# Router logits from extra columns of two projections, and the second router's two layer norms in one

**Profiler page.** One profiled execution on the slowest core, in us unless ns is written; L12 is line 12 of the kernel. 1 busy time (PEld: TensorE's weight loads), 2 busy tenths in 40 slices (PEclk: granted clock), 3 DMA queues, 4 the chain that ended last, 5 costly groups with the idle time before them and its releaser, 6 DMA issues.

```text
span 1266.0 us, 19443 instructions
## 1 busy us (share of the span) xinstructions
PE 1027.7 (81%) x6690; PEld 835.5 (66%) x6691; DVE 543.3 (43%) x957; ACT 293.3 (23%) x704; POOL 353.0 (28%) x417
## 2 busy tenths in 40 slices
PE   7996178888369999999945999945529999999992
PEld 5673166777359999999943323214519999999982
DVE  3938887895610000000025999998460000000004
ACT  3350210101102111121115200001404433434431
POOL 4050589900013333333332200000302333333320
PEclk8978599889579999999986999977559999999995
DMA  3039600008554545445530844408624554544535
GB/s 129 1 73 143 109 1 1 1 1 353 244 192 185 185 170 193 176 174 195 170 149 1 178 90 90 90 0 347 260 98 160 186 185 170 193 176 174 195 100 203
DMA packets 32562, 181.67 MB, mean 144 GB/s; under 512 B 6689, under 2 KB 8865, under 8 KB 19489
## 3 DMA queue, kind: packets, MB, share of 16 engines
q1 hardware_dynamic: 24456, 154.98, 36.7%
q0 software_dynamic: 7920, 25.70, 6.2%
q10 hardware_dynamic: 144, 0.44, 0.1%
HBM read 58.53 MB, written 16.52 MB: 59 GB/s over the span
## 4 chain that ended last, share of the span: by engine, by line
PE 59%; DVE 24%; POOL 8%; DMA 4%; ACT 2%; issue 2%; SPq 0%; DVEq 0%; POOLq 0%; ACTq 0%
PE PS L1366 22%; PE PS L1377 21%; DVE arena L1171 12%; POOL shared L459 3%; POOL blocks L462 3%; PE PS L1290 2%; PE PS L1329 2%; DVE tokens L1130 2%; PE PS L1227 2%; DVE stats L968 1%; PE PS L1357 1%; PE PS L1220 1%; PE PS L1313 1%; PE PS L1250 1%; DMA blocks<-th_d,cur_g 1%
## 5 line engine op out<-in xcount | busy, mean ns | idle before, releaser
L1366 PEld LDWEIGHTS PS<-blocks,tokens 128*128 128x128 f32 x2496 | 296.0, 195 | 8.8 <-issue 2.0
L1366 PE MATMUL PS<-blocks,tokens 128*128 128x128 f32 x2496 | 297.0, 278 | 3.7 <-ACT blocks L686 1.9
L1377 PE MATMUL PS<-arena,blocks 128*128 x1248 | 282.6, 380 | 1.8 <-DVE blocks L1115 0.9
L1377 PEld LDWEIGHTS PS<-arena,blocks 128*128 128x128 f32 x1248 | 231.1, 190 | 30.7 <-issue 2.6
L1171 DVE SCALAR_TENSOR_TENSOR arena<-arena,shared 128x480 f32<-128x480 f32 (+12 forms) x240 | 153.6, 711 | 0.0
L1290 PE MATMUL PS<-ctab,tokens 128*128 128x128 f32 x800 | 109.2, 292 | 36.6 <-ACT tokens L611 22.0
L1113 DVE COPY blocks<-PS 128x256 f32<-128x256 f32 x39 | 16.6, 424 | 281.1 <-PE PS L1377 281.1
L1115 DVE TENSOR_TENSOR blocks<-PS,tokens 128x256 f32<-128x256 f32 x39 | 16.6, 425 | 279.6 <-PE PS L1377 279.6
L1290 PEld LDWEIGHTS PS<-ctab,tokens 128*128 128x128 f32 x800 | 95.0, 150 | 51.2 <-DVE tokens L903 37.9
L903 DVE TENSOR_TENSOR tokens<-arena,PS 128x1024 f32<-128x1024 f32 x96 | 109.6, 1211 | 9.0 <-ACT PS L605 5.9
L489 POOL DMA_INDIRECT y_d<-blocks,cur_s x78 | 78.1, 1001 | 60.7 <-POOL cur_s L505 59.1
(11 more groups left out here) (198 smaller groups left out, 1038.8 us busy)
## 6 DMA issues: line engine op xcount, KB each, us to landing
tokens<-arena SPq DMA_DIRECT2D x78, 1024.0 KB, 4.7
arena<-in_ex SPq DMA_DIRECT2D x16, 2048.0 KB, 24.1
arena<-arena SPq DMA_DIRECT2D x80, 171.0 KB, 3.8
arena<-y_d SPq DMA_DIRECT2D x16, 512.0 KB, 7.4
arena<-arena SPq DMA_DIRECT2D x8, 600.0 KB, 14.2
th_d<-tokens POOLq DMA_DIRECT2D x2, 2048.0 KB, 11.5
arena<-arena SPq DMA_DIRECT2D x8, 320.0 KB, 10.7
arena<-arena SPq DMA_DIRECT2D x8, 300.0 KB, 10.8
```

The lines of the kernel that those rows point to most:

```text
L1366: ins = T.matmul(PS[:, 1 + 2 * buf + j // 4, (j % 4) * P:(j % 4 + 1) * P], w1cur[buf][:, k * HID + j * P:k * HID + (j + 1) * P], xT[:, k], ...
L1377: ins = T.matmul(PS[:, 5, 0:C], hT[buf][:, j], arena[:, bass.ds(e * EW + (KC * HID + j * C), C)], start=(j == 0), stop=(j == KH - 1))
```

**Timings so far.**

| what | before |
| --- | --- |
| time, median of 3 runs | 1268.83 us |
| profiled execution, its own time | 1267.79 us |
| its span | 1266.0 us |
| TensorE busy | 1027.7 us, 81% |
| VectorE busy | 543.3 us, 43% |
| ScalarE busy | 293.3 us, 23% |
| GpSimd busy | 353.0 us, 28% |
| granted TensorE clock, 285 to 309 us | 1.00 |
| granted clock, 309 to 327 us and 327 to 351 us | 0.56 and 0.50 |
| granted clock, 859 to 869 us and 890 to 940 us | 0.74 and 0.50 |
| first expert matmul (L1366) of MoE 1, of MoE 2, starts at | 360.16 us, 947.29 us |

**Reference program.**

```python
x = x + _L0_conv_ref(_ln_c(x), ...)          # deformable convolution, ends in out @ out_w + out_b
t = _to_tokens(x)
t = t + _L0_ffn_ref(_ln_t(t), ...)           # MoE 1
x = _from_tokens(t, x)
x = x + _L1_conv_ref(_ln_c(x), ...)          # gated 7x7 convolutions, end in conv1x1(h, w_out, b_out)
t = _to_tokens(x)
t = t + _L1_ffn_ref(_ln_t(t), ...)           # MoE 2
x = _from_tokens(t, x)

def _ln_t(v, eps=1e-05):                     # over the channels of a token
    m = jnp.mean(v, axis=-1, keepdims=True)
    s = jnp.var(v, axis=-1, keepdims=True)
    return (v - m) / jnp.sqrt(s + eps)

# MoE 1, of 8 experts with 1024 hidden units
gate_logits = jnp.einsum('bnd,ed->bne', x, gate_w)
top_logits, top_idx = jax.lax.top_k(gate_logits, K)              # K = 2
weights = jax.nn.softmax(top_logits.astype(jnp.float32), axis=-1)
# out = sum over the two experts of weight * (relu(x @ w1) @ w2)

# MoE 2
x_norm = _layernorm(x, ln_g, ln_b)           # a second norm, then gain and bias
logits = xf @ gate_w                         # xf = x_norm by token
probs = jax.nn.softmax(logits, axis=-1)
dispatch_w, expert_idx = jax.lax.top_k(probs, TOP_K)
# out = x + sum over the two experts of weight * (gelu(xf @ w1 + b1) @ w2 + b2)
```

**Modification.** Eight columns are added to each of the two projection weights: out_w (and w_out) times the gate. These products are made on the chip: TensorE turns the weight matrix, ScalarE copies it, TensorE multiplies. So one projection gives a tile's new tokens and, in 8 more columns, their share of the raw logits. The share of the tokens from before the projection comes from 16 small products of the old turned tokens with the gate, added separately; VectorE then subtracts mean times the gate's column sums and multiplies by the reciprocal of the standard deviation. For MoE 1 all preparation stands on TensorE between the input projection (L1263) and the second channel norm (L1220); for MoE 2 the weight product stands before the turning of the tokens for the second convolution block, and the 16 small products after its last 7x7 convolution. The transposes of normalised tokens for the routers are gone. MoE 1's norm is applied by ScalarE. MoE 2's second norm is folded into the scale of the first: 1/sqrt(var*(1+1e-5) + 1e-10). Its residual, x plus the normalised x, is now one scale and bias on ScalarE instead of an add on GpSimd. The copy that ends a turning writes one 512-element piece instead of two, and the fused projection (L1419) reads its tokens in runs of 32.

```diff
         mv = sb("mv", NT * 2)
-        std16 = sb("std16", NT)
-        rs16 = sb("rs16", NT)
-        nb16 = sb("nb16", NT)
+        std2 = sb("std2", 2 * NT)
+        rs2 = sb("rs2", 2 * NT)
+        nb2 = sb("nb2", 2 * NT)
+        std16, rs16, nb16 = (a[:, 0:NT] for a in (std2, rs2, nb2))
+        gate_q = sb("gate_q", KC * E + 3 * E)
         idx_g = sb("idx_g", SLOT_BLOCKS, I32)
...
-        thT = [blocks[:, i * 2 * C:(i + 1) * 2 * C].rearrange("p (t k n) -> p t k n", t=2, k=KC) for i in range(2)]
-
         onehot_i = blocks[:, 0:NT * P].bitcast(BF16).rearrange("p (a i) -> p a i", i=P)
...
         in_block = shared[:, OB:OB + OB // 2].bitcast(BF16).rearrange("p (a b) -> p a b", b=SLOT_BLOCKS)
+        raw_logits, prep_logits, mean_part = rt[6], rt[9], rt[7]
+        gate_g = gate_q[:, 0:KC * E].rearrange("p (k e) -> p k e", k=KC)
+        gate_sum, gate_bias, gate_lnb = (gate_q[:, (KC + i) * E:(KC + i + 1) * E] for i in range(3))
+        turned_a = arena[:, EW * E - 1920:EW * E - 1920 + KC * C].rearrange("p (k c) -> p k c", k=KC)
+        turned_c = blocks[:, 1792:1792 + KC * C].rearrange("p (k c) -> p k c", k=KC)
         rcmp = shared[:, OB + OB // 2:OB + OB // 2 + 2 * NT * 15]
...
                 sp.wait_ge(M[m]["routed"], 1)
-                if m == 1:
-                    sp.wait_ge(M[1]["resid"], 1)
...
                 if m == 1:
-                    nc.gpsimd.tensor_tensor(tok, tok, ures, ALU.add).then_inc(s["resid"], 1)
-                    pool.wait_ge(s["turned"], NT // 2)
                     pool.dma_start(b2_sb, b2_row.partition_broadcast(P)).then_inc(s["b2"], 16)
...
                 nc.scalar.activation(xi[HALO][:, HALO + t, :], PS[:, t % 8, 0:C], ACT.Copy).then_inc(s_xpe, 1)
+            act.wait_ge(s_gw, 1)
+            nc.scalar.activation(turned_a.rearrange("p k c -> p (k c)"), PS[:, 4, :], ACT.Copy).then_inc(s_gwo, 1)
             act.wait_ge(s_x[1], 16)
...
             ins.then_inc(s_xct, 1)
+            act.wait_ge(s_gw, 2)
+            nc.scalar.activation(wpart("out_w").rearrange("p (k o) -> p k o", k=KC)[:, :, C:], PS[:, 5, 0:KC * E].rearrange("p (k e) -> p k e", k=KC), ACT.Copy)
+            nc.scalar.activation(gate_q[:, KC * E:(KC + 2) * E], PS[:, 5, KC * E:(KC + 2) * E], ACT.Copy)
+            nc.scalar.activation(prep_logits, PS[:, 5, P:2 * P], ACT.Copy).then_inc(s_gwo, 1)
             channel_norm(1, x1)
...
-            for g in range(NG):
-                std_of(g, M[0]["stat"], M[0]["std"], "eps5")
+            def raw_out(m, g, s_made, bank):
+
+                for t in range(g * GT, (g + 1) * GT):
+                    act.wait_ge(s_made, t + 1)
+                    nc.scalar.activation(raw_logits[:, t * E:(t + 1) * E], PS[:, bank(t), C:C + E], ACT.Copy).then_inc(M[m]["logits"], 1)
+
+            for g in range(NG + 1):
+                if g < NG:
+                    raw_out(0, g, s_tok, lambda t: t % 6)
+                    std_of(g, M[0]["stat"], M[0]["std"], "eps5")
+                if g:
+                    normalise(tok3, g - 1, M[0]["scale"], M[0]["normed"])
...
-                def turned_out(g):
-
-                    for i in range(g * GT // 2, (g + 1) * GT // 2):
-                        act.wait_ge(s["turned"], i + 1)
-                        if i >= 2:
-                            act.wait_ge(s["logits"], i - 1)
-                        if m == 0:
-                            ins = nc.scalar.activation(thT[i % 2].rearrange("p t k n -> p (t k n)"), PS[:, i % 4, :], ACT.Copy)
-                        else:
-                            for k in range(KC):
-                                ins = nc.scalar.activation(thT[i % 2][:, :, k], PS[:, i % 4, :].rearrange("p (t k n) -> p t k n", t=2, k=KC)[:, :, k],
-                                                           ACT.Identity, bias=ln_gb[:, KC + k:KC + k + 1], scale=ln_gb[:, k:k + 1])
-                        ins.then_inc(s["turned_out"], 1)
-
                 if m == 1:
-                    act.wait_ge(s_moew, 48)
-                    for c in range(NG + 2):
-                        if c < NG:
-                            std_of(c, s["stat"], s["std"], "eps5")
-                        if 1 <= c <= NG:
-                            std_of(c - 1, s["stat2"], s["std2"], "eps5")
-                        if c >= 2:
-                            normalise(u3, c - 2, s["scale2"], s["normed"])
-                        if c >= 3:
-                            turned_out(c - 3)
-                    turned_out(NG - 1)
-                else:
-                    for g in range(NG):
-                        turned_out(g)
+                    tiles_2 = lambda a, g: a[:, NT + g * GT:NT + (g + 1) * GT]
+                    for g in range(NG + 1):
+                        if g < NG:
+                            raw_out(1, g, s_cx, lambda t: (6 + t) % 8)
+                            std_of(g, s["stat"], s["std"], "eps5")
+                            nc.scalar.activation(tiles_2(std2, g), mv[:].rearrange("p (t v) -> p t v", v=2)[:, g * GT:(g + 1) * GT, 1], ACT.Sqrt,
+                                                 bias=const("eps55"), scale=1.0 + 1e-5).then_inc(s["std"], 1)
+                        if g:
+                            act.wait_ge(s["scale"], g)
+                            for t in range((g - 1) * GT, g * GT):
+                                ins = nc.scalar.activation(th3[:, t], tok3[:, t], ACT.Identity, bias=nb2[:, NT + t:NT + t + 1], scale=rs2[:, NT + t:NT + t + 1])
+                            ins.then_inc(s["normed"], 1)
                 act.wait_ge(s["chosen"], 1)
...
                     nc.scalar.activation(rt[8][:, 32:48], rt[8][:, 32:48], ACT.Exp).then_inc(s["exp"], 1)
+                    for t in range(NT):
+                        ins = nc.scalar.activation(tok3[:, t], tok3[:, t], ACT.Identity, bias=nb2[:, t:t + 1], scale=rs2[:, t:t + 1])
+                    ins.then_inc(s["resid"], 1)
...
+            act.wait_ge(s_moew, 48)
+            for k in range(KC):
+                nc.scalar.activation(gate_g[:, k], gate_sb[:, (KC + k) * E:(KC + k + 1) * E], ACT.Copy, scale=ln_gb[:, k:k + 1])
+            act.wait_ge(s_gw, 3)
+            nc.scalar.activation(turned_c.rearrange("p k c -> p (k c)"), PS[:, 6, :], ACT.Copy).then_inc(s_gwo, 1)
+            act.wait_ge(s_gw, 4)
+            nc.scalar.activation(cpart("w_out").rearrange("p (k o) -> p k o", k=KC)[:, :, C:], PS[:, 7, 0:KC * E].rearrange("p (k e) -> p k e", k=KC), ACT.Copy)
+            nc.scalar.activation(gate_q[:, KC * E:], PS[:, 7, KC * E:(KC + 3) * E], ACT.Copy).then_inc(s_gwo, 1)
             for g in range(NG + 1):
...
                 act.wait_ge(s_ct, i + 1)
-                for k in range(KC):
-                    ins = nc.scalar.activation(pair_of(xT2[:, k], i), all_bands(turned(i)[:, :, k]), ACT.Copy)
-                ins.then_inc(s_cto, 1)
+                nc.scalar.activation(xT2[:, :, 2 * i * P:2 * (i + 1) * P].rearrange("p k (t n) -> p t k n", t=2),
+                                     PS[:, i % 4, :].rearrange("p (t k n) -> p t k n", t=2, k=KC), ACT.Copy).then_inc(s_cto, 1)
             act.wait_ge(s_wc, 32)
...
-            def normalise(src, dst, g, s_std, s_done):
-
-                tiles = slice(g * GT, (g + 1) * GT)
-                dve.wait_ge(s_std, g + 1)
-                link(V.reciprocal(rs16[:, tiles], std16[:, tiles]))
-                for t in tiles_of(g):
-                    ins = V.tensor_scalar(dst[:, t], src[:, t], mv3[:, t, 0:1], rs16[:, t:t + 1], ALU.subtract, ALU.mult)
-                ins.then_inc(s_done, 1)
-
             def scale_of(g, s_std, s_done):
...
+            per_e = lambda a: a.rearrange("p (t e) -> p t e", e=E)
+            over_t = lambda a: a.unsqueeze(1).broadcast_to([P, NT, E])
+            over_e = lambda a: a.unsqueeze(2).broadcast_to([P, NT, E])
+
+            def centre_logits(m):
+
+                dve.wait_ge(M[m]["logits"], NT)
+                V.tensor_tensor(per_e(mean_part), over_e(mv3[:, :, 0]), over_t(gate_sum), ALU.mult)
+                link(V.tensor_tensor(rt[0], raw_logits, prep_logits, ALU.add))
+                link(V.tensor_tensor(rt[0], rt[0], mean_part, ALU.subtract))
+
+            link(V.tensor_tensor(per_e(prep_logits), per_e(prep_logits), over_t(gate_bias), ALU.add))
             for g in range(NG + 1):
...
                         dve.wait_ge(s_op, t + 1)
-                        V.tensor_tensor(tok3[:, t], PS[:, 4 + t % 4, 0:C], rowpart("out_b"), ALU.add).then_inc(s_tok, 1)
+                        V.tensor_tensor(tok3[:, t], PS[:, t % 6, 0:C], rowpart("out_b"), ALU.add).then_inc(s_tok, 1)
                     dve.wait_ge(s_tok, (g + 1) * GT)
                     stats_of(tok3, g, M[0]["stat"])
+                else:
+                    centre_logits(0)
                 if g:
-                    normalise(tok3, th3, g - 1, M[0]["std"], M[0]["normed"])
+                    scale_of(g - 1, M[0]["std"], M[0]["scale"])
+            dve.wait_ge(M[0]["scale"], NG)
```

(143 more changed lines are left out.)

**Outcome.** New time over old: 0.9755, so faster.

The changed kernel takes 1237.68 us (median of 4 runs, 1234.51 to 1242.04) against 1269.65 us (4 runs, 1266.98 to 1272.64): ratio 0.9755, 95% interval 0.9733 to 0.9777, or 32.0 us less. The profiled execution was the slowest of the four, 1242.04 us with a span of 1240.2 us, so the two traces differ by 25.8 us only.

The account below looks back on a forecast made before the run. The prediction took the path that sets the end to change in three places, the expert weights becoming MoE 2's gate: 17 - 16 - 31 = -30 us, giving 1239 us, 8 times in 10 between 1230 and 1249.

Parts of the forecast that it names:

- Preparation for MoE 1 ahead of the second channel norm: Before the second channel norm: turning, copies and 32 added matmuls are not hidden, with a cooler norm start; +17 us.
- Router 1: MoE 1's routing: the projection sets the pace, routing ends about 17 us sooner, at 334 in the old count; -16 us.
- the expert weights and the routing would meet: MoE 1: expert weights, landed by 335 us, start no sooner, while routing ends at 334, so the two gates meet.
- Router 2: MoE 2: routing ends near 906 instead of 939.3, weights landing near 908 gate the first expert matmul; -31 us.
- four small operations ahead of the projection: MoE 2's router: small operations put ahead of the projection's 16 tiles cost 1.3 us.
- The expert loops and the final part stay.: Expert loops and the end of the kernel: no change in time expected.
- the sum, 17 - 16 - 31: Whole kernel: preparation for MoE 1, its router and MoE 2's router together give -30 us.
- The way to end slower: All three places: added matmuls at half clock (18 + 12 + 6 us), weight loads slip 5 us each; 1276 us.

**Why the prediction was nearly right in sum, and where its steps were off.**

**What made the kernel faster.** The second router. From the start of the projection to the first expert matmul of MoE 2 the path shrank from 88.5 to 54.7 us, by 33.8 us, against 32.0 us of the whole kernel (1269.7 to 1237.7). Gone are the second normalisation and its statistics, the turning and gate products (18 us on the chain), and 5.7 us in which one small VectorE operation, which otherwise takes 0.3 us, waited while GpSimd added the residual. (The Trainium skill, SBUF — State Buffer, Who interferes with whom, says that a VectorE operation with two inputs in SBUF and a GpSimd one that reads SBUF exclude each other. The trace agrees: GpSimd's addition ran from 906.83 to 915.64 us, a reduction on VectorE with one input took 0.29 us in that time, and the next operation, with two inputs, started at 909.80 and ended at 915.78.) Timeline of the kernel before (start, length, engine, line, operation, operands, count, idle before):

```profile
906.83 8.81 POOL L475 TENSOR_TENSOR tokens<-tokens 128x4096 f32<-128x4096 f32 x1 [6.81 <-DMA th_d<-tokens]
...
909.48 0.29 DVE L1016 TENSOR_REDUCE blocks<-blocks 128x16 f32<-128x128 f32 x1
909.80 5.98 DVE L1017 TENSOR_TENSOR blocks<-blocks 128x128 f32<-128x128 f32 x1
```

With MoE 1 left as it was and only MoE 2 changed, the kernel took 1236.3 us, as little as with both: the other half adds nothing where the change puts its preparation. But not all of this is the idea's. The change also makes tables longer, and the kernel before with these longer tables alone took 1262.4 us against 1270.1 us: 7.7 us (4.6 to 9.0 by the interval) are the layout's, and MoE 2's half on top of it is worth 26.1 us. How the gain in the second router divides into its parts is read from the traces; no run takes them apart.

**Step by step.**

- *Preparation for MoE 1 ahead of the second channel norm, with a cooler start of the norm, forecast +17 us.* The mechanism was right, the size too small: the stage grew from 14.8 to 34.1 us, by 19.3, and the norm behind it by 3.2 in both profiles of the changed kernel (whether the change did this stays open, below). The 32 token products were taken at 10.63 us, from 32 matmuls of one column whose first 5 us ran at a granted clock of 0.82; they took 13.84 us, at a granted clock of 0.50 throughout. With them left out the stage was 14.0 us shorter. What the forecast did not ask is whether they had to stand there: moved behind the offsets' reduction, where TensorE had waited 24.9 us, they cost nothing. The stage ahead of the norm was 14.2 us shorter, no other grew by as much as 1 us, and the kernel took 1221.1 us, against 1240.7 us of the changed kernel beside it (3.5 us between the two profiles are the first norm's clock). So placed, MoE 1's half gains too: by the stages it gives back 17.3 us in the router for 5.1 us of preparation.
- *Router 1, forecast -16 us.* Measured -15.0 us, from 40.0 to 25.0. The new projection began at a granted clock of 0.58 (309 to 312 us), where the old one had 1.00; compared with the old router in the same layout, 42.3 us, the gain was 17.3, so that MoE 1's half about pays for its preparation and no more. That the expert weights and the routing would meet was right: from choosing to the first expert matmul it took 33.1 us before and 33.2 after.
- *Router 2, forecast -31 us with the weights as the new gate.* Measured -32.6 us: 33.8 us in the router, less 1.2 us for four small operations ahead of the projection, as forecast. The weights were the gate, 2.5 us behind the indices; with a quarter of them not loaded the router took 54.4 us instead of 54.7, as the gather of the first rows stands close behind.
- *"The expert loops and the final part stay."* They did, within 0.1 us in MoE 2. But *the sum, 17 - 16 - 31, lacked a term*, and this is the step that failed: between the second norm and router 1 the forecast saw only what depends on the norm. The taps are a stage of 152 us that GpSimd's products and additions pace for the most part. Its 27 additions into the taps ran in 1.21 us instead of 1.41, and the stage lost 6.5 us: 5.2 in GpSimd's part, and 1.3 behind it on TensorE, at a granted clock of 1.00 where it was 0.80 before. Nothing in them was changed but where their operands lie, since 19 columns were added to the tables ahead of them: the kernel before with that layout alone had the same faster additions, and its taps took the same 6.5 us less.

So the forecast, 1239 us, came within 1.3 us of the measured 1237.7 since its errors went both ways, which is in part luck: without the layout's 6.5 us, which it did not foresee, it would have been some 5 us too low. By the two traces they are +2.3 us in the preparation and +3.2 in the norm behind it, +1.0 in router 1, +0.5 in the convolutions, -1.6 in router 2 and -6.5 in the taps. The sum is -1.1 us. Another 5.1 us lie in two stages that hold nothing changed, 3.7 up to the input projection and 1.4 from the offsets' projection on; the profiled execution was the slowest of the four, so that the traces differ by 25.8 us only where the medians differ by 32.0. These 5.1 us go with the granted clock: 0.76 instead of 0.88 in the first norm, 0.80 instead of 0.89 in the offsets' projection. With two experts' weights not loaded, and the same instructions up to there, it was 0.88 and 0.87, and the two stages took 47.5 and 45.2 us, as in the kernel before (47.4 and 45.0). The changed kernel's eight runs lie between 1234.5 and 1242.7 us.

**The way to end slower** was that the added matmuls are paid at the half clock in all three places and the loads slip. The first place was paid so. After the last 7x7 convolution the 32 products (10.7 us) ran beside VectorE's work, and neither they nor the weight product of MoE 2 stand on the chain of waits. MoE 2's loads slipped by some 2 us and not by 5: the last weights landed 49.3 us after the first was asked for, about 47 us in the kernel before. The 1276 us given for this way do not follow from its terms either: 36 us of matmuls and 10 us of slips against the 47 us gained in the two routers come to about the time of the kernel before.

**What stays open.** Why the additions are faster in the new layout was not taken apart, only that it is the layout. Nor are the 3.2 us of the second channel norm shown to be the change's: with the products moved away from it the norm took 30.4 us, with them left out, and TensorE's instructions the same up to there, 27.1, and with the whole preparation ahead of it, in the kernel that loads six experts, 27.2. What decides the granted clock of such a stretch was not tried.

**What to carry to other kernels.**

Work that is added to save a chain must itself be put beside something: 32 small matmuls cost 14 us in front of a norm and nothing some 80 us later, where TensorE waited for other engines. When a chain is shortened next to a large transfer, reckon first when the transfer lands: here 34 us were to be had, and the weights and the first gather then stood within a few us of the end. And a change that lengthens a table moves every tile behind it, so its effect on unrelated engines has to be measured by itself before the difference is credited to the idea.

**What the runs showed of the hardware that was not expected.**

- GpSimd's fp32 addition of 128x576 elements took 1.41 us in one layout and 1.21 us in another, the same in all 27 cases each; its addition of a bias to 128x4096 elements took 9.18 us before and 7.67 us with the new layout. Another of 128x4096, the tokens plus a row that stands behind MoE 2's tables, went from 7.74 to 9.21 us in the changed kernel, off the path, where those tables are longer too, and took 7.62 us with the first tables lengthened alone. A product of 128x576 elements ahead of the taps, made three times, went from 1.40 to 1.69 us in the new layout: the effect goes both ways.
- TensorE kept a granted clock of 0.50 (1.2 GHz) through 14 us in which the trace has it busy 98% of the time, with matmuls of 8 columns, as the windows of the changed kernel show (stretch, its length, busy us and records of each engine, granted clock, DMA share, GB/s); they cost 0.43 us each there, as much as one of 256 columns at the full clock in the input projection.

```profile
71.00:85.00 14.00, 13.67 (x64) 13.57 (x64) 0.00 (x0) 0.29 (x3) 10.65 (x3) 0.50 0.06 14
```

- Executions of the same instructions differ by up to 4.0 us within the first 52 us (input projection reached at 47.4 or 51.3 us), with a granted clock in the first norm of 0.88 or 0.76.
